# A decoder layer on one core: twelve row buffers and a shared sum in the last phase, list scatters moved in the first

## The chip, the cores and the metric

The kernel runs on one core of a Trainium2 chip. The number that counts is the device time of one execution in microseconds (us). Five engines work side by side, each with its own stream of instructions and tied to the others by semaphores: TensorE (PE in the profile, PEld its weight loads), VectorE (DVE), ScalarE (ACT), GpSimd (POOL) and SyncE (SP), which here only issues DMAs. DMAs run on sixteen DMA engines that all queues share.

## The reference

The input is x, 64 sequences of 64 tokens, so 4096 tokens of 256 features, and a context of the same shape. Three blocks follow each other, each adding to x:

```
x = x + attention_1(layernorm(x))            # per head: masked q k^T, times v, no softmax
x = x + attention_2(layernorm(x), context)   # 16x16 softmax over heads, per token
x = x + ffn(layernorm(x))                    # h + routed + shared
    h      = layernorm(x); r = rmsnorm(h)
    shared = silu(r @ sg) * (r @ su) @ sd
    routed = sum over the 4 best of 32 experts of weight_k * expert_k(r)
```

Each token is sent to four experts. An expert multiplies its rows by w13 (256 x 256), forms silu(g) * u, and multiplies by w2 (128 x 256). The result of a token is the residual (x, h and the shared part together) plus four expert rows, each times its weight.

## The kernel before

The 4096 tokens are cut into NT = 32 tiles of 128 tokens. `resid` holds all 32 tiles of the residual in on-chip memory from start to end. There are three phases.

**The pipeline.** It has 37 steps written out by `pipeline`. Each step handles six token tiles at different stages, named A0, A1, A2, T1, T2 and C for lags of 0 to 5 steps: the first attention is in A0 to A2, the second in A2 to T2, and C is the norm, the shared expert, the choice of the experts and the sending of the rows. The order of the work on each engine is written out by hand in the `step` function of that engine. In C, VectorE makes `y`, the normalized tile, which GpSimd adds to the residual (line 1283, semaphore `res_ok`). VectorE waits for that sum before it makes `pk` and adds the shared result (lines 1062 and 1064), and at the end of its step it writes `slot`, four destination rows per token (line 1101). GpSimd then issues four indirect DMAs that write the 128 rows to `expert_rows` (`enter_rows`, line 1268), and four more that write the token numbers to `token_lists` (`enter`, line 1275). In the same step it adds the output bias of the second attention to another tile (line 1286, stage A2), so its order in a step is: sum of y, sum of the bias, wait for `slot`, four row scatters, four list scatters. The sum of y of the next tile stands behind all eight.

**The experts.** After the pipeline a short plan gives `eid`, the expert of each of MT = 160 blocks of 128 rows. SP loads one block at a time into `xg` (line 440), TensorE flips it and multiplies it, ScalarE copies the expert's w13 for the next block (`stage`), and GpSimd scatters each block of results to `results` (line 1314) by token and choice. When all 160 scatters have landed it raises `rows_ready`.

**The last phase.** For each token tile n SP loads the four expert rows of 128 tokens, 512 KB (`load_tile3`, line 459), into one of four buffers `er`, which lie in the memory of `w2`. VectorE sums them in four instructions: line 1205 takes row 0 and the residual, line 1209 the rows 1 to 3, each a multiplication by a weight per token and an addition. The result goes to one of four buffers `fin` of 128 KB. SP waits for it, stores it to `out` (`finish`, line 468) and then issues the load of tile n + 4 into the buffer just freed. Both kinds of DMA are on SP's queue. Before VectorE writes `fin` again, it waits for the store of tile n - 4 (`out_done`). ScalarE copies the four weights of a tile to `wcol` (line 874). `token_tiles` runs the first four tiles written out and the other 28 in a loop of seven turns.

Of the kernel before, what the change touches and what calls it, by code (L numbers as in the profile page):

```python
# [45 lines left out]
def decoder_layer_kernel(nc, a, out):  # L46
# [24 lines left out]
    with ExitStack() as ctx:  # L71
# [6 lines left out]
        def sem(name):  # L78
# [133 lines left out]
        wcol = sb("wcol", [P, 2, TOPK])  # L212
# [15 lines left out]
        gap_all = v_flat[:, 3 * P:3 * P + NT * TOPK].rearrange("p (t k) -> p t k", k=TOPK)  # L228
        hot = c_t[:].rearrange("p b k t -> p (b k t)")[:, 0:EC * MT].rearrange("p (c t) -> p c t", c=EC)
# [6 lines left out]
        er = prod.rearrange("p b (k d) -> p b k d", k=TOPK)  # L236
# [28 lines left out]
            cidx_ok spare_ok rows_ready again_col again_in again_out wcol_ok part_ok fin_ok""".split()  # L265
# [83 lines left out]
        def token_tiles(eng, step):  # L349

            for q in range(4):
                step(Step(eng, 0, q, 4))
            with eng.Fori(1, NT // 4) as turn:
                for q in range(4):
                    step(Step(eng, turn, q, 4))
# [14 lines left out]
        def _(sp):  # L370
# [87 lines left out]
            def load_tile3(n, buf):  # L458
                sp.dma_start(er[:, buf, :, :], choices[bass.ds(n * P, P)]).then_inc(er_in[buf], 16)

            sp.wait_ge(s["rows_ready"], 1)
            for buf in range(4):
                load_tile3(buf, buf)

            def finish(st):
                sp.wait_ge(s["fin_ok"], st.done(0))
                gate(sp, s["tick"])
                sp.dma_start(out_d[bass.ds(st.n * P, P), :], fin[:, st.q, :]).then_inc(out_done[st.q], 16)
                if not st.fixed or st.n + 4 < NT:
                    load_tile3(st.n + 4, st.q)  # L470

            with sp.Fori(0, NT // 4 - 1) as turn:
                for q in range(4):
                    finish(Step(sp, turn, q, 4))
            for n in range(NT - 4, NT):
                finish(Step(sp, n // 4, n % 4, 4))
# [247 lines left out]


        @block.scalar
        def _(act):
# [143 lines left out]

            def step3(st):
                st.wait("fin_ok", 2)
# [3 lines left out]
            token_tiles(act, step3)  # L877
# [512 lines left out]
```

## Time and profile before

| What | us |
| --- | --- |
| Three runs: median (lowest to highest) | 1020.39 (1015.22 to 1020.46) |
| The profiled execution's own time | 1020.43 |
| Its span in the profile | 1018.6 |
| Busy in the span: PE | 863.3 (85%) |
| PEld | 728.5 (72%) |
| DVE | 734.9 (72%) |
| ACT | 500.2 (49%) |
| POOL | 459.1 (45%) |

The time of an execution is the span plus 1.8 us around it. The busy shares are averages over phases with different limits: the pipeline runs up to about 690 us, the experts up to about 947, the last phase from there to the end, where PE does nothing and DVE is busy nearly all the time. So each part of the change is to be read in its own stretch. The chain of waits, followed back from the last instruction, shows in each stretch which engine set the pace.

### The profile page before, as it was taken

How to read it: one execution, taken by the hardware profiler on the slowest of the kernel's cores; microseconds unless marked ns; L12 is line 12 of the kernel's file. 1: busy time of each engine (PE TensorE's matmuls, PEld its weight loads, DVE VectorE, ACT ScalarE, POOL GpSimd, SP SyncE). 2: the span in 40 equal slices, each digit the busy share in tenths (PEclk: the TensorE clock that was granted, in tenths of full speed). 3: DMA queues.
4: the chain of work that ended last, by engine and by line, in shares of the span. 5: the costliest groups of instructions: out<-in, count | busy, mean ns of one | idle time of the engine just before them, and what ended most of it. 6: DMA issues, size and time to landing. Idle time of an engine off the chain costs nothing.

```text
span 1018.6 us, 39309 instructions
## 1 busy us (share of the span) xinstructions
PE 863.3 (85%) x14715; PEld 728.5 (72%) x14715; DVE 734.9 (72%) x2231; ACT 500.2 (49%) x1478; POOL 459.1 (45%) x516
## 2 busy tenths in 40 slices
PE   2888988999999999999999997749999999999000
PEld 2666777777878788787787875538999999899000
DVE  3245877888888888888888887636666666565698
ACT  2444544555655656556565653214555555555000
POOL 4000334554545536455354554664666666566100
PEclk9888999999999999999999999558999999999555
DMA  9999664111111111111111122415555555554797
GB/s 316 427 422 416 199 153 153 49 35 31 47 35 44 39 30 50 35 44 38 31 50 34 44 66 64 126 44 143 172 171 168 172 172 172 159 170 151 259 319 267
DMA packets 82629, 140.50 MB, mean 138 GB/s; under 512 B 14097, under 2 KB 66961, under 8 KB 80401
## 3 DMA queue, kind: packets, MB, share of 16 engines
q1 hardware_dynamic: 59984, 65.55, 21.8%
q0 software_dynamic: 17920, 37.84, 10.9%
q10 hardware_dynamic: 4544, 34.64, 8.2%
q8 instruction: 121, 1.98, 1.0%
q14 instruction: 60, 0.48, 0.2%
HBM read 62.29 MB, written 75.69 MB: 135 GB/s over the span
## 4 chain that ended last, share of the span: by engine, by line
PE 65%; issue 12%; POOL 8%; DVE 8%; DMA 3%; ACT 2%; ACTq 1%; DVEq 0%; SPq 0%; another core or an unknown queue 0%; POOLq 0%
PE TA L509 9%; PE S L509 8%; POOL results L1314 6%; PE QQ L529 5%; PE QQ L538 5%; PE KK L538 5%; PE KK L518 4%; PE S L592 3%; PE QQ L708 3%; PE KK L708 3%; PE TB L574 3%; PE S L719 3%; DVE w L1209 3%; PE S L625 2%; PE QQ L504 2%
## 5 line engine op out<-in xcount | busy, mean ns | idle before, releaser
L1268 POOL DMA_INDIRECT expert_rows<-hrow,slot x128 | 124.0, 969 | 246.1 <-DVE slot L1101 205.9
L1314 POOL DMA_INDIRECT results<-v_s,rows_u x160 | 153.4, 959 | 104.4 <-issue 84.2
L1275 POOL DMA_INDIRECT token_lists<-tid,slot x128 | 125.5, 981 | 39.0 <-issue 39.0
L719 PE MATMUL S<-w,ao 128*128 x320 | 96.4, 383 | 0.3 <-DVE ao L1164 0.3
L708 PE MATMUL QQ<-kblk,pr_t 128*128 128x128 f32 x640 | 85.5, 277 | 1.3 <-DVE kblk L1159 1.3
L708 PE MATMUL KK<-kblk,v_t 128*128 128x128 f32 x640 | 84.9, 276 | 0.0
L708 PEld LDWEIGHTS QQ<-kblk,pr_t 128*128 128x128 f32 x640 | 78.6, 194 | 1.6 <-DVE kblk L1159 1.6
L708 PEld LDWEIGHTS KK<-kblk,v_t 128*128 128x128 f32 x640 | 78.2, 193 | 0.2
L529 PE MATMUL QQ<-pr_t,v_s 32*32 32x32 f32 x4096 | 61.1, 198 | 19.7 <-issue 10.5
L750 ACT COPY pr_t<-w 128x512 f32 x80 | 49.5, 618 | 54.8 <-issue 42.4
L529 PEld LDWEIGHTS QQ<-pr_t,v_s 32*32 32x32 f32 x4096 | 49.1, 109 | 35.8 <-issue 17.5
L518 PEld LDWEIGHTS KK<-w 32*32 32x32 f32 x4096 | 43.0, 106 | 41.9 <-issue 41.6
L750 ACT COPY v_t<-w 128x512 f32 x80 | 49.5, 619 | 41.4 <-issue 41.3
L1170 DVE COPY v_s<-S 128x256 f32<-128x256 f32 x160 | 66.5, 416 | 4.3 <-DMA results<-v_s,rows_u 3.7
L509 PE MATMUL TA<-w,c_t 128*128 128x512 f32 x128 | 68.0, 657 | 0.4 <-issue 0.4
L538 PEld LDWEIGHTS QQ<-xT,w 128*128 128x128 f32 x512 | 65.0, 199 | 2.6 <-ACT xT L750 0.8
L538 PE MATMUL QQ<-xT,w 128*128 128x128 f32 x512 | 65.2, 283 | 0.5 <-ACT xT L750 0.5
L538 PE MATMUL KK<-xT,w 128*128 128x128 f32 x512 | 62.7, 275 | 1.6 <-issue 1.2
L1286 POOL TENSOR_TENSOR resid<-resid,b_x 128x256 f32<-128x256 f32 x32 | 23.4, 732 | 84.8 <-ACT x1n L763 84.8
L538 PEld LDWEIGHTS KK<-xT,w 128*128 128x128 f32 x512 | 59.9, 192 | 1.9 <-issue 1.9
L1164 DVE TENSOR_TENSOR ao<-QQ,ao 128x128 f32<-128x128 f32 x80 | 23.3, 292 | 46.9 <-ACT ao L867 46.8
L1164 DVE TENSOR_TENSOR ao<-KK,ao 128x128 f32<-128x128 f32 x80 | 23.3, 292 | 46.5 <-ACT ao L867 46.4
(221 smaller groups left out, 2087.8 us busy)
## 6 DMA issues: line engine op xcount, KB each, us to landing
expert_rows<-resid ACTq DMA_DIRECT2D x16, 2048.0 KB, 32.7
soft<-expert_rows SPq DMA_DIRECT2D x160, 128.0 KB
w<-results SPq DMA_DIRECT2D x32, 512.0 KB, 4.7
w<-in_w SPq DMA_DIRECT2D x5, 2048.0 KB
c_t<-in_ctxT SPq DMA_DIRECT2D x32, 128.0 KB
out<-soft SPq DMA_DIRECT2D x32, 128.0 KB, 3.5
results<-v_s,rows_u POOLq DMA_INDIRECT x160
expert_rows<-hrow,slot POOLq DMA_INDIRECT x128
```

The lines of the kernel that those rows point to most:

```text
L509: last = mm(bank, lhs[:, k, :], w[:, k], start=(k == 0 and not biased), stop=(k == KC - 1))
L518: done = mm(KK[r, c * PADW:(c + 1) * PADW], q_t[r, c].rearrange("p h t -> p (h t)"), k_t[r, c].rearrange("p h t -> p (h t)"), start=True, ...
L529: done = mm(QQ[r, c * PADW:(c + 1) * PADW], v_s[r, st.par(T2), c, :], pr_t[r, c, :], start=True, stop=True)
L538: last = mm(bank[:, (f * KC + c) * P:(f * KC + c + 1) * P], w_f[:, n + f, k, c * P:(c + 1) * P], xT[:, k, :], start=(k == 0), stop=(k == K ...
L708: last = mm(bank[:, half * P:(half + 1) * P], stage[st.par(1)][:, k, half * FF:(half + 1) * FF], xgT[:, st.par(1), k, :], start=(k == 0), ...
L719: mm(S[:, st.par(2, 4), 0:D], ag[:, st.par(2), :], w2[:, bass.ds(e, 1), :].rearrange("p o d -> p (o d)"), start=True, stop=True).then_inc( ...
L750: nc.scalar.copy(dst_, src).then_inc(s[done], 1)
L1164: tt(ag[:, st.par(1), :], (QQ, KK)[st.par(1)][:, FF:2 * FF], sg[:, st.par(1), :], ALU.mult).then_inc(s["ag_ok"], 1)
L1170: nc.vector.tensor_copy(eo[:, st.par(2, 4), :], S[:, st.par(2, 4), 0:D]).then_inc(s["eo_ok"], 1)
L1268: gp.indirect_dma_start(out=expert_rows_d, out_offset=bass.IndirectOffsetOnAxis(ap=slot[:, st.par(C), k:k + 1], axis=0), in_=hrow[:, st.pa ...
L1275: gp.indirect_dma_start(out=list_d, out_offset=bass.IndirectOffsetOnAxis(ap=slot[:, st.par(C), k:k + 1], axis=0), in_=tid[:, st.par(C), k: ...
L1314: gp.indirect_dma_start(out=results_d, out_offset=bass.IndirectOffsetOnAxis(ap=rows_u[:, st.tile(SCATTER):st.tile(SCATTER) + 1], axis=0), ...
```

## The change

It has two parts that don't touch each other.

**Last phase.** `er` now has twelve buffers (`SLOTS`) and lies in the memory of `w13`. SP issues twelve loads at once, and from then on, as before, a store and then the load of a tile twelve further on. `fin` keeps its four buffers. Tiles 2, 5, 8, ... 29 (ten of the 32, `summed_by_pe`) are summed by TensorE: one matmul of the identity with the residual and four with a diagonal matrix of the weights of one choice, all into one bank. ScalarE makes the four diagonals of a tile ahead of time, and copies the sum to `fin`. VectorE sums the other 22. `wcol` is gone, the loops are written out.

**Pipeline.** GpSimd's order in a step is now: sum of y, the four list scatters of the tile before, sum of the bias, wait for `slot`, four row scatters. One more `enter` follows the last step.

```diff
+        dg = c_t[:].rearrange("p b k t -> p (b k t)").rearrange("p (b k t) -> p b k t", b=2, k=TOPK)
-        er = prod.rearrange("p b (k d) -> p b k d", k=TOPK)
+        SLOTS = 12
+        er = w13[:].rearrange("p e k f -> p (e k f)").rearrange("p (b k d) -> p b k d", k=TOPK, d=D)
+        slot_in = [(er_in[q], 0) for q in range(4)] + [(g_in[q], 16 * (MT // 4)) for q in range(4)]
+        slot_in += [(c_in[q], 16 * (NT // 4)) for q in range(4)]
+        def loaded(eng, n):
+            signal, before_ = slot_in[n % SLOTS]
+            eng.wait_ge(signal, before_ + 16 * (n // SLOTS + 1))
+        def summed_by_pe(n):
+            return n % 3 == 2
 @@ sync
-            for buf in range(4):
-                load_tile3(buf, buf)
-            def finish(st):
-                sp.wait_ge(s["fin_ok"], st.done(0))
-                sp.dma_start(out_d[bass.ds(st.n * P, P), :], fin[:, st.q, :]).then_inc(out_done[st.q], 16)
-                if not st.fixed or st.n + 4 < NT:
-                    load_tile3(st.n + 4, st.q)
+            for n in range(SLOTS):
+                load_tile3(n)
+            for n in range(NT):
+                if summed_by_pe(n):
+                    sp.wait_ge(s["fin_act"], pe_sums(n) + 1)
+                else:
+                    sp.wait_ge(s["fin_ok"], n - pe_sums(n) + 1)
+                sp.dma_start(out_d[n * P:(n + 1) * P, :], fin[:, n % 4, :]).then_inc(out_done[n % 4], 16)
+                if n + SLOTS < NT:
+                    load_tile3(n + SLOTS)
 @@ tensor
+            for n in filter(summed_by_pe, range(NT)):
+                m = pe_sums(n)
+                bank = (TA, TB)[m % 2]
+                loaded(pe, n)
+                if m >= 2:
+                    pe.wait_ge(s["fin_act"], m - 1)
+                mm(bank[:, 0:D], ident[:], resid[:, n, :], start=True, stop=False)
+                pe.wait_ge(s["dg_ok"], m + 1)
+                for k in range(TOPK):
+                    last = mm(bank[:, 0:D], dg[:, m % 2, k, :], er[:, n % SLOTS, k, :], start=False, stop=(k == TOPK - 1))
+                last.then_inc(s["sum_ps"], 1)
 @@ scalar
-                nc.scalar.copy(wcol[:, st.par(0), :], route[:, bass.ds(st.n, 1), 2, :].rearrange("p o k -> p (o k)")
-                               ).then_inc(s["wcol_ok"], 1)
+            def diagonals(n):
+                ...
+                for k in range(TOPK):
+                    last = A_(dg[:, m % 2, k, :], ident[:], ACT.Identity, scale=route[:, n, 2, k:k + 1])
+                last.then_inc(s["dg_ok"], 1)
+            diagonals(mine[0])
+            for n in mine:
+                if n + 3 < NT:
+                    diagonals(n + 3)
+                m = pe_sums(n)
+                act.wait_ge(s["sum_ps"], m + 1)
+                if n >= 4:
+                    act.wait_ge(out_done[n % 4], 16 * (n // 4))
+                copy(fin[:, n % 4, :], (TA, TB)[m % 2][:, 0:D], "fin_act")
 @@ vector
+            for n in range(NT):
+                if summed_by_pe(n):
+                    continue
+                rows, w = er[:, n % SLOTS], route[:, n, 2, :]
+                loaded(v, n)
+                if n >= 4:
+                    v.wait_ge(out_done[n % 4], 16 * (n // 4))
+                stt(part[:, 0, :], rows[:, 0, :], w[:, 0:1], resid[:, n, :], ALU.mult, ALU.add).then_inc(s["part_ok"], 1)
+                ...
 @@ gpsimd
             def step(st):
                 if st.on(C):
                     st.wait("y_ok", C)
                     tt(row(st, C), row(st, C), y[:], ALU.add).then_inc(s["res_ok"], 1)
+                if st.on(C + 1):
+                    enter(st, C + 1, range(TOPK))
                 if st.on(A2):
                     st.wait("x1n_ok", A2)
                     tt(row(st, A2), row(st, A2), b_x[:, 3, :], ALU.add).then_inc(s["bo_ok"], 1)
                 if st.on(C):
                     ...
                     st.wait("slot_ok", C)
                     gate(g, s["tick"])
                     enter_rows(st, range(TOPK))
-                    enter(st, range(TOPK))
             pipeline(g, step)
+            enter(Step(g, STEPS // 2, STEPS % 2), C + 1, range(TOPK))
```

## Rows read from the trace of the kernel before

**Rows 1.** The windows (busy us per engine, PEclk, DMA share, GB/s), by stretch.

```profile
523.00:541.00 18.00, 17.94 (x409) 14.70 (x399) 15.92 (x49) 10.81 (x35) 9.23 (x10) 1.00 0.13 40
...
636.00:690.00 54.00, 31.27 (x471) 22.84 (x471) 27.71 (x112) 11.18 (x34) 32.48 (x36) 0.53 0.29 86
...
951.00:952.00 1.00, 0.00 (x0) 0.00 (x0) 0.88 (x2) 0.00 (x0) 0.00 (x0) 0.50 1.03 414
951.00:1016.00 65.00, 0.00 (x0) 0.00 (x0) 59.82 (x128) 5.80 (x30) 0.00 (x0) 0.50 0.92 309
```

**Rows 2.** Timeline of POOL, one late pipeline step (start, us, engine, line; idle before).

```profile
530.08 0.96 POOL L1268 DMA_INDIRECT expert_rows<-hrow,slot  x1 [0.30 <-issue]
...
536.23 0.74 POOL L1283 TENSOR_TENSOR resid<-resid,y 128x256 f32<-128x256 f32 x1
536.91 0.74 POOL L1286 TENSOR_TENSOR resid<-resid,b_x 128x256 f32<-128x256 f32 x1
544.15 0.98 POOL L1268 DMA_INDIRECT expert_rows<-hrow,slot  x1 [6.50 <-DVE slot L1101]
```

**Rows 3.** Timeline of DVE and PE in full steps: mask_h, its reader, the shared sum.

```profile
520.42 0.37 DVE L1048 TENSOR_REDUCE mask_h<-oh 128x32 bf16<-128x128 f32 x1
521.25 0.18 PE L641 MATMUL TB<-mask_h,before 128*128 128x32 bf16 x1
...
539.81 0.41 DVE L1064 TENSOR_TENSOR resid<-resid,TB 128x256 f32<-128x256 f32 x1
```

**Rows 4.** The tile top: one line of it (ns min/median/max, first and last start).

```profile
L1036 DVE TENSOR_SCALAR dl<-top x32: 208/794/802, 107.3 to 672.3; 128x4 f32<-128x4 f32 x32
```

**Rows 5.** Timeline of DVE and POOL where the pipeline drains.

```profile
631.13 0.29 DVE L1062 TENSOR_TENSOR pk<-oh,TB 128x128 f32<-128x128 f32 x1 [0.94 <-POOL resid L1283]
...
644.26 0.79 DVE L1040 CAST topf<-topi 128x4 f32<-128x4 uint32 x1
644.93 0.73 POOL L1283 TENSOR_TENSOR resid<-resid,y 128x256 f32<-128x256 f32 x1
645.08 0.74 DVE L1042 TENSOR_TENSOR oh<-expert_row,topf 128x128 f32<-128x128 f32 x1
...
672.63 0.16 DVE L1040 CAST topf<-topi 128x4 f32<-128x4 uint32 x1
672.83 0.29 DVE L1042 TENSOR_TENSOR oh<-expert_row,topf 128x128 f32<-128x128 f32 x1
673.86 0.19 PE L642 MATMUL TB<-seen,ones_h 128*128 128x32 bf16 x1
675.34 0.29 DVE L1062 TENSOR_TENSOR pk<-oh,TB 128x128 f32<-128x128 f32 x1 [1.74 <-POOL resid L1283]
```

**Rows 6.** The chain of waits (start, us, what) where the last phase begins.

```profile
947.51 3.55 DMA w<-results
951.08 0.50 DVE w L1205
...
953.05 0.49 DVE w L1205
```

**Rows 7.** Timeline of DVE and SP, the end of the last phase.

```profile
1014.28 0.48 DVE L1205 SCALAR_TENSOR_TENSOR w<-w,wcol,resid 128x256 f32<-128x256 f32 x1
1015.84 0.48 DVE L1209 SCALAR_TENSOR_TENSOR soft<-w,wcol 128x256 f32<-128x256 f32 x1
```

**Rows 8.** DMA issues of SP's queue (KB each, us from issue to landing).

```profile
w<-in_wk SPq DMA_DIRECT2D x1, 256.0 KB, 3.8
...
w<-in_WvT SPq DMA_DIRECT2D x1, 256.0 KB, 7.0
```

**Rows 9.** The tile out: the time from issue to landing.

```profile
DMA to landing us min/median/max: 1.7/3.5/4.2
```

**Rows 10.** TensorE at the lower clock, and ScalarE, for the sizes nearest to the new ones.

```profile
647.45 2.08 PE L509 MATMUL S<-W_o,attT 128*128 128x256 f32 x4
...
940.45 0.28 ACT L867 ACTIVATE ao<-QQ 128x128 f32<-128x128 f32 x1 [0.28 <-PE QQ L708]
```

More of the change, by code:

```diff
@@ L347, in row_tiles, with pe_sums @@
                 step(Step(eng, n // UNROLL, n % UNROLL, UNROLL, MT))
[L349 to L355, printed above, removed]
+        slot_in = [(er_in[q], 0) for q in range(4)] + [(g_in[q], 16 * (MT // 4)) for q in range(4)]
[5 more added lines that the diff above has]
+            return n % 3 == 2
+        def pe_sums(n):
+            return n // 3
         def heads(flat):
@@ L456, in _, with load_tile3 @@
                 feed(Step(sp, n // UNROLL, n % UNROLL, UNROLL, MT))
[L458 to L459 removed]
+            def load_tile3(n):
+                sp.dma_start(er[:, n % SLOTS, :, :], choices[n * P:(n + 1) * P]).then_inc(slot_in[n % SLOTS][0], 16)
             sp.wait_ge(s["rows_ready"], 1)
[L462 to L476 removed]
+            for n in range(SLOTS):
[8 more added lines that the diff above has]
+                    load_tile3(n + SLOTS)
             for n in range(4):
@@ L1195, in _ @@
                 tt(cidx[:], cb[:], number[:], ALU.add).then_inc(s["cidx_ok"], 1)
-            def step3(st):
-                b = st.par(0)
-                rows = er[:, st.q]
-                v.wait_ge(er_in[st.q], st.dma(0, 4))
-                st.wait("wcol_ok", 0)
-                if st.on(4):
-                    v.wait_ge(out_done[st.q], st.dma(4, 4))
-                stt(part[:, 0, :], rows[:, 0, :], wcol[:, b, 0:1], row(st, 0), ALU.mult, ALU.add).then_inc(s["part_ok"], 1)
+            parts = 0
+            for n in range(NT):
[6 more added lines that the diff above has]
+                stt(part[:, 0, :], rows[:, 0, :], w[:, 0:1], resid[:, n, :], ALU.mult, ALU.add).then_inc(s["part_ok"], 1)
                 for k in range(1, TOPK):
-                    v.wait_ge(s["part_ok"], st.n * (TOPK - 1) + k)
-                    to = part[:, k, :] if k < TOPK - 1 else fin[:, st.q, :]
-                    stt(to, rows[:, k, :], wcol[:, b, k:k + 1], part[:, k - 1, :], ALU.mult, ALU.add
+                    parts += 1
+                    v.wait_ge(s["part_ok"], parts)
+                    to = part[:, k, :] if k < TOPK - 1 else fin[:, n % 4, :]
+                    stt(to, rows[:, k, :], w[:, k:k + 1], part[:, k - 1, :], ALU.mult, ALU.add
                         ).then_inc(s["part_ok" if k < TOPK - 1 else "fin_ok"], 1)
-            token_tiles(v, step3)
         @block.gpsimd
@@ L1270, in enter_rows, with enter @@
                         in_=hrow[:, st.par(C), :], in_offset=None).then_inc(h_sent[st.par(C)], 16)
-            def enter(st, ks):
+            def enter(st, lag, ks):
                 for k in ks:
                     gp.indirect_dma_start(
-                        out=list_d, out_offset=bass.IndirectOffsetOnAxis(ap=slot[:, st.par(C), k:k + 1], axis=0),
-                        in_=tid[:, st.par(C), k:k + 1], in_offset=None).then_inc(sent[st.par(C)], 16)
+                        out=list_d, out_offset=bass.IndirectOffsetOnAxis(ap=slot[:, st.par(lag), k:k + 1], axis=0),
+                        in_=tid[:, st.par(lag), k:k + 1], in_offset=None).then_inc(sent[st.par(lag)], 16)
             def step(st):
@@ L1287, in step @@
                 if st.on(C):
-                    if st.fixed and st.n == C:
+                    if st.n == C:
                         g.wait_ge(z_in, 16 * FILLS)
```

10 lines of the change are left out of this document (5 added, 5 removed).

## The prediction

> **What bounds the kernel now.** First I read the windows, one stretch after the other, because the two parts of the change lie in different stretches [rows 1]. In a late step of the pipeline PE is busy 17.94 of 18 us: TensorE sets the pace there, and GpSimd stands idle 6.50 us before its scatters, until VectorE has written `slot` [rows 2]. So in the full steps GpSimd's order isn't on the path. Where the pipeline drains, PE is busy 31 of 54 us at a clock share of 0.53, and POOL 32 of 54: the stages go one after the other, and whoever waits there costs time. In the last phase PE does nothing, DVE is busy 59.82 of 65 us, and the DMA engines show 0.92 busy at 309 GB/s. Both are nearly full, which is what matters most below.
>
> Then the timelines of POOL and DVE in the drain [rows 5], and the chain at the start of the last phase: the loads go out at 947.51, the first has landed 3.55 us later, and from 951.08 on VectorE sums [rows 6]. Two tiles start at 951.08 and 953.05, 1.97 us apart; a tile of four instructions costs 1.965 us where no loop turn falls between. The last tile starts at 1014.28, its last instruction ends at 1016.32 [rows 7], and the span ends 2.27 us later with the store. 32 tiles in 65.24 us are 2.04 each.
>
> **Last phase: the work.** VectorE now has 22 tiles: 22 x 1.965 = 43.2 us instead of 65.2. If nothing else bound, the phase would get 22 us shorter. The wcol copies go and were beside other work. TensorE gets five matmuls of 128x256 a tile; at the lower clock, which it has here, four take 2.08 us [rows 10], so five take 2.6 us. ScalarE gets four 128x128 activations, 0.28 us each [rows 10], and one copy, for which I take 0.4: 1.5 us. Both are due once in three tiles, in which VectorE spends 3.9 us, so they cost nothing; the diagonals of the first tile are made while the first load is under way. If that cover were gone (period under 2.6 + 0.4 us), they would set the pace; nothing else lets the period fall there.
>
> **Last phase: the DMAs.** Bytes don't change: 32 loads of 512 KB and 32 stores of 128 KB. With the queue full of loads the rate was 414 GB/s [rows 1], a load then takes 524,288 / 414,000 = 1.27 us. A store at the same rate would take 0.32, so load and store together (a pair) at least 1.58 us. From above: 65 us at 309 GB/s make 2.12 us a pair, at a share of 0.92 that is 1.95 us of busy engines, but a packet that waits is counted in it too, as the shares over 1 suggest. I take 1.68, near the lower end, because the new queue is always full as in the 951 to 952 row, with 0.1 us for the store's smaller packets. Already 32 pairs are 54 us against VectorE's 43: DMA becomes the bound, and 22 us can't be had.
>
> What is more, stores and loads share one queue, and the four `fin` buffers stay. I take it that a queue is served in order. For it speak two loads of one size at the start, landing 3.8 us after their issue and, five issues further down SP's queue, 7.0 us [rows 8], and the store, which takes 1.7 us alone but 3.5 in the median, with the last tile's load ahead of it [rows 9]. Then, on the trace's own clock:
> - Twelve loads are issued from 947.51 on. The first lands at 951.06, the twelfth 11 x 1.27 later, at 965.0.
> - Tiles 0 to 3 are summed by about 957. Their stores stand behind all twelve loads. Store 0 lands at 965.0 + 0.4 + about 0.6 for the slowest of the DMA engines = 966.0. Tile 4 needs its `fin` buffer: VectorE waits from 957 to 966, 9 us for nothing. This is the new wait. Behind it on VectorE are all later tiles; ScalarE's copy of tile 5 waits likewise.
> - From there a pair goes every 1.68 us (VectorE would do a tile every 1.31), until load 31, which SP issues after store 19. It lands at 965.0 + 20 x 1.68 = 998.6.
> - Store 20 is behind load 31 and lands 1.0 us later, at 999.6. Only then can tile 24 be written. VectorE's tiles 24, 25, 27, 28, 30, 31 follow without a wait, 6 x 1.965 = 11.8 us, to 1011.4. With the 2.27 us at the end: 1013.7 instead of 1018.6, **4.9 us less**.
> In short, the end is 980.1 + 20 pairs: 1011.7 for 1.58, 1019.1 for 1.95. So the part gives between -6.9 and +0.5 us. The loads that run ahead are stored data that VectorE must still work off after the queue is empty.
>
> The Trainium skill (DMA: Bandwidth & Descriptors, Queues, rings and completion order) says that a DMA engine consumes the descriptors of a ring in order; by that rule the wait above is certain, and if it didn't hold, the second rival below would be the forecast. [rows 8, 9] agree with it, without a queue twelve deep among them.
>
> **Pipeline, full steps.** All ten instructions of GpSimd stay (two sums, eight scatters), in a new order. Counting on from the fourth row scatter at 530.08 [rows 2]: the sum of y starts 1.1 later, at 531.2 instead of 536.23; four list scatters follow at 1.26 us each, and the bias sum ends between 537.5 and 537.9 instead of 537.65. VectorE needs the sum of y at 539.81 [rows 3], so being 5 us early buys nothing there. The bias sum is needed three steps later, and `slot` comes 6.5 us after GpSimd is free. The tid and slot buffers are rewritten two steps later, a list scatter now one step; it is still in time. Value: 0 for some 27 full steps. There is a cost to bound: the small `dl` takes 0.79 us in the median, beside the sums, and 0.21 at least [rows 4], so a sum holds up VectorE's work on on-chip operands. It now may end 0.2 us later. `mask_h` ends at 520.79 and TensorE takes it at 521.25 [rows 3]: the 0.2 fits.
>
> **Pipeline, drain.** Here I go step by step [rows 5].
> - At 631.13 VectorE waited 0.94 us for the sum of y. That wait goes. But the bias sum of the same step now runs to about 632.0, across the small ones at 630.9 to 631.9 (`seen` and its neighbours), which may be held until then. Between 0 and 0.94; I take 0.
> - At 644.26 and 645.08 `topf` and `oh` took 0.79 and 0.74 us; undisturbed, at 672.63 and 672.83, 0.16 and 0.29. That is 1.08 us, next to the sum of y at 644.93. It moves to 640, where VectorE waits for TensorE anyway. The same pair of long ones stands once more, a step later. 2 x 1.08 = 2.16, of which at least 1.3 should show.
> - At 675.34 VectorE waited 1.74 us for the last sum of y; next it would wait for the matmul that starts at 673.86, so `pk` starts at about 674.0: 1.34 less.
> Sum: **3.5 us less**, between 2.2 and 4.4. What is late next is GpSimd itself: it has four row scatters, a sum and four list scatters per step, 10.9 us, and the steps are 13 to 15 us apart, so it keeps up; its row scatters still wait for `slot` alone. The list scatters of the last tile land with the same distance to the plan. All that follows shifts by the same.
>
> **The sum.** The profiled execution took 1020.43 us (span 1018.6), practically the median of 1020.39. 1020.43 - 3.5 - 4.9 = **1012.0 us**, with the bounds 1009.1 and 1018.7 as the forecast's own range. About 0.5% or 5 us is what can be told from no change.
>
> **The rivals.**
> - The mixed queue is slow (no gain in the last phase). If the busy share of 0.92 is real work, a pair is 1.95 us, and the last phase ends at 1019.1; with half or all of the drain's gain the time is 1017 to 1019. For it: the shares in [rows 1] leave little room. Against: the share would have to hold no waits. The Trainium skill (DMA: Bandwidth & Descriptors, Where 436 GB/s comes from) gives about 358 GB/s as the HBM limit per core; by that a pair would be 1.83 us and the end of the phase 1016.7. The trace's 414 GB/s doesn't agree with it. 15 in 100.
> - Stores don't wait behind loads. Then VectorE never waits for `fin`, DMA alone bounds: load 31 at 998.6, one tile and the store after it, 998.6 + 2.0 + 2.3 = 1002.9, 15.7 less; time 1001.2. Against it are [rows 8, 9], but neither is twelve deep. 15 in 100.
> - Slower: the two sums of GpSimd, once side by side, now hold up VectorE twice in each full step. A hold costs 0.79 - 0.21 = 0.58 us [rows 4]. VectorE is busy 15.92 of 18 us [rows 1], so it decides only if the hold sits ahead of `mask_h` and moves it by more than the some 0.3 us to spare before TensorE; then TensorE waits in each of 27 steps, up to 27 x 0.58 = 15.7 us: 1012.0 + 15.7 = 1027.7. Against: the first sum moves to where VectorE runs on TensorE's results. 8 in 100.
> - The drain's gain doesn't come, as another engine holds each step: 1015.5. 6 in 100.
>
> **How the numbers follow.** The forecast has 56 in 100. Faster by over 0.5% (under 1015.3) are most of the forecast (0.50) and the stores that don't wait (0.15), with a little of the drain case: 0.67. Within 0.5%: the slow queue, the rest of the forecast and of the drain case: 0.25. Slower: 0.08. The range of 1001 to 1019 takes in both ends of the pair's cost and the second rival's centre; it leaves out its lower half and the slower case, under 2 in 10.
>
> **What would show it.** In the profile after: VectorE idle for some 9 us from about 953 to 962 (3.5 earlier than on the old clock) before the tile that comes after tile 3, released by a DMA of out; stores whose time to landing is above 6 us in the median, against 3.5; a DMA share near 1 until loads end, and then six VectorE tiles without a wait. In the drain: no wait of `pk` for POOL, `topf` at 0.16. It is wrong if VectorE's waits are for loads (then the queue is slow or doesn't keep order), if the PE gaps in the full steps grow, or if the last phase is under 56 us from the first load's issue.

## The result

The changed kernel takes 1001.25 us (median of 4 runs, 1000.86 to 1009.27) against 1017.81 us (4 runs, 1010.31 to 1020.46) for the one before on the same chip. The ratio is 0.9875, with a 95% interval of 0.9833 to 0.9918. Measured once more beside other kernels it was 0.9886 (0.9855 to 0.9917). So the change gains 1.1 to 1.2%, some 12 us. Forecast were 1012.0 us, 8.4 less than the profiled execution of before, and a range of 1001 to 1019. The measured time lies inside that range by a quarter of a microsecond, which is luck as much as foresight: executions of one kernel differ by up to 10 us here. As a ratio the forecast was 0.9917, at the upper end of both intervals.

The profiled execution of the changed kernel took 1001.04 us, with a span of 999.4. Against before's span of 1018.6 that is 19.2 us less, more than the 12 that the ratios give. Cut at four landmarks (the first row scatter of the fifth tile from the end, where the drain begins, that of the last tile, the first load of the last phase, the end), the two traces differ like this:

| Stretch | before | after | difference | forecast |
| --- | --- | --- | --- | --- |
| up to the drain's first row scatter | 618.73 | 610.98 | -7.75 | 0 |
| drain | 59.11 | 55.52 | -3.6 | -3.5 |
| plan and experts | 269.67 | 268.34 | -1.3 | 0 |
| last phase, first load's issue to the end | 71.1 | 64.6 | -6.5 | -4.9 |

The drain is near its forecast, and the last phase gained more than forecast. The -1.3 says nothing: plan and experts take between 267.8 and 269.7 us in all fourteen traces, with either order. The -7.75 was not forecast at all. The experiments ask what it is, and whether the mechanism claimed for the last phase is the real one.

### The profile page after: what moved, and what is told of

The parts are those of the page before. It is cut to its first block, busy times and chain, and to the rows that moved or that the text cites. A ratio compares the mean times of both kernels' runs of the same rounds, so it can differ in the third digit from the quotient of the medians.

```text
span 999.4 us, 39097 instructions
## 1 busy us (share of the span) xinstructions
PE 890.6 (89%) x14815; PEld 749.1 (75%) x14815; DVE 719.0 (72%) x2191; ACT 510.0 (51%) x1496; POOL 460.0 (46%) x516
## 4 chain that ended last, share of the span: by engine, by line
PE 76%; issue 7%; DVE 5%; DMA 4%; POOL 3%; ACT 2%; ACTq 1%; SPq 0%; another core or an unknown queue 0%; DVEq 0%; POOLq 0%
PE TA L511 9%; PE S L511 8%; PE QQ L710 5%; PE KK L710 5%; PE QQ L540 5%; PE QQ L531 5%; PE KK L540 5%; PE S L721 5%; PE KK L520 4%; POOL results L1342 3%; PE TB L576 3%; PE S L594 3%; DMA out<-soft 2%; PE TB L506 2%; PE S L627 2%
## 5 line engine op out<-in xcount | busy, mean ns | idle before, releaser
L531 PE MATMUL QQ<-pr_t,v_s 32*32 32x32 f32 x4096 | 57.7, 198 | 15.2 <-DVE pr_t L978 7.3
L531 PEld LDWEIGHTS QQ<-pr_t,v_s 32*32 32x32 f32 x4096 | 48.1, 109 | 28.7 <-issue 12.7
L520 PE MATMUL KK<-w 32*32 32x32 f32 x4096 | 51.6, 196 | 8.5 <-issue 8.5
```

The costliest lines, as they stand in the source:

```text
L520: done = mm(KK[r, c * PADW:(c + 1) * PADW], q_t[r, c].rearrange("p h t -> p (h t)"), k_t[r, c].rearrange("p h t -> p (h t)"), start=True, ...
L531: done = mm(QQ[r, c * PADW:(c + 1) * PADW], v_s[r, st.par(T2), c, :], pr_t[r, c, :], start=True, stop=True)
```

## The profile after

**The last phase.** The windows of the changed kernel (busy us per engine, PEclk, DMA share, GB/s), to be set beside [rows 1]:

```profile
941.00:942.00 1.00, 1.00 (x2) 0.83 (x3) 0.93 (x3) 0.00 (x0) 0.00 (x0) 0.50 1.01 410
935.00:998.00 63.00, 33.76 (x100) 22.95 (x100) 41.52 (x88) 13.10 (x42) 0.00 (x0) 0.74 0.85 331
970.00:982.00 12.00, 8.92 (x26) 5.93 (x26) 9.22 (x20) 3.47 (x12) 0.00 (x0) 0.75 1.04 410
986.00:998.00 12.00, 1.04 (x5) 0.57 (x3) 10.61 (x23) 0.75 (x2) 0.00 (x0) 0.65 0.23 77
```

DVE is busy 41.5 us in place of 59.8, as 22 tiles instead of 32 should be. The DMA share is 0.85 over the phase, lower than before's 0.92, but that is an average over two stretches. From 939 to 982 it is 1.03 to 1.04 at 408 to 412 GB/s: the DMA engines are full, with loads alone and with loads and stores mixed. From 986 on, when the loads have landed, it is 0.23, and VectorE is busy 10.61 of 12 us. So the phase is bound by the DMA engines first and by VectorE at its end. The timeline of VectorE shows why it has so much left to do there (start, us, line; idle before and what ended it):

```profile
942.30 0.48 DVE L1232 SCALAR_TENSOR_TENSOR w<-w,route,resid 128x256 f32<-128x256 f32 x1
...
952.94 0.49 DVE L1232 SCALAR_TENSOR_TENSOR w<-w,route,resid 128x256 f32<-128x256 f32 x1 [8.59 <-DMA out<-soft]
...
985.38 0.48 DVE L1232 SCALAR_TENSOR_TENSOR w<-w,route,resid 128x256 f32<-128x256 f32 x1 [1.11 <-DMA out<-soft]
...
987.34 0.48 DVE L1232 SCALAR_TENSOR_TENSOR w<-w,route,resid 128x256 f32<-128x256 f32 x1
...
995.18 0.48 DVE L1232 SCALAR_TENSOR_TENSOR w<-w,route,resid 128x256 f32<-128x256 f32 x1
...
996.73 0.48 DVE L1237 SCALAR_TENSOR_TENSOR soft<-w,route 128x256 f32<-128x256 f32 x1
```

Tile 3 is done at 944.35. Tile 4 waits 8.59 us, and what ends the wait is a DMA of out: the store of tile 0, which stands behind twelve loads. At the end, tiles 24 to 31 but for 26 and 29 follow each other every 1.96 us without a wait, 985.38 to 997.21. Both were forecast. They belong together: while VectorE stands, the DMA engines work on at full rate, and the rows that they bring are what VectorE has to sum after the last load. The table of waits (us in total, times, longest) says the same of the whole phase:

```profile
ACT soft L764 <- DMA out<-soft: 29.7, 8, 7.5
DVE w L1232 <- DMA out<-soft: 15.0, 8, 8.6
...
DVE w L1232 <- DMA w<-results: 7.4, 1, 7.4
```

VectorE waits for loads once, for the first. All its other waits are for stores. In between, the first VectorE tiles of successive triples start at 960.89, 965.67, 970.44, 975.22, 980.26 and 985.38: mostly 4.78 us for three pairs, 1.593 per pair of load and store. The last two are 5.04 and 5.12; from tile 4 (952.94) to tile 24 (985.38) the mean is 1.62 per pair. The shares of TensorE and ScalarE are off the path: per tile PE is busy (14.0 + 12.7 + 4.5 + 3.4) / 10 = 3.5 us and ACT 4 x 0.39 + 0.37 = 1.9, once in 4.78 us.

The DMA issues of the same stretch (KB each, median us to landing), against the 3.5 of [rows 9]:

```profile
w<-results SPq DMA_DIRECT2D x32, 512.0 KB, 5.3
out<-soft SPq DMA_DIRECT2D x32, 128.0 KB, 4.2
```

**The drain.** DVE's timeline, to be set beside [rows 5]:

```profile
636.06 0.16 DVE L1066 CAST topf<-topi 128x4 f32<-128x4 uint32 x1
636.26 0.29 DVE L1068 TENSOR_TENSOR oh<-expert_row,topf 128x128 f32<-128x128 f32 x1
637.64 0.29 DVE L1088 TENSOR_TENSOR pk<-oh,TB 128x128 f32<-128x128 f32 x1 [0.62 <-PE TB L644]
...
664.01 0.29 DVE L1088 TENSOR_TENSOR pk<-oh,TB 128x128 f32<-128x128 f32 x1 [0.59 <-PE TB L644]
```

`topf` and `oh` are short, `pk` no longer waits for POOL but for TensorE, and the wait is 0.6 us where it was 1.74.

**The full steps.** PE is busy 17.92 of 18 us, as before. But a step, from a tile's first row scatter to the next tile's, mostly lasts 17.76 us, and 17.89 before. That was not forecast.

## The experiments

They all change one thing in the changed kernel, or do one part of it alone. One table holds what the traces show. "Step" is the usual length of a full step, "drain" and "last phase" as above; the ratio is to the kernel before, with its interval.

| Kernel | ratio | step | drain | last phase |
| --- | --- | --- | --- | --- |
| before | 1 | 17.89 | 59.1 | 71.1 |
| changed | 0.9875 (0.9833 to 0.9918) | 17.76 | 55.5 | 64.6 |
| changed, again | 0.9886 (0.9855 to 0.9917) | 17.76 | 55.0 | 64.7 |
| GpSimd's order alone | 0.9952 (0.9921 to 0.9982) | 17.76 | 55.1 | 70.8 |
| last phase alone | 0.9959 (0.9936 to 0.9982) | 17.89 | 58.2 | 66.5 |
| 12 rows, 12 results | 0.9786 (0.9751 to 0.9822) | 17.76 | 55.4 | 55.2 |
| 6 rows, 4 results | 0.9848 (0.9809 to 0.9887) | 17.76 | 55.4 | 61.6 |
| 6 rows, 12 results | 0.9816 (0.9771 to 0.9862) | 17.76 | 55.4 | 58.2 |
| 12 and 12, VectorE alone | 0.9945 (0.9910 to 0.9981) | 17.76 | 55.4 | 68.9 |
| 12 and 4, stores on GpSimd | 0.9948 (0.9915 to 0.9981) | 17.76 | 55.0 | 69.7 |
| 12 and 12, stores on GpSimd | 0.9836 (0.9778 to 0.9894) | 17.76 | 55.6 | 62.6 |
| bias sum ahead of the lists | 0.9865 (0.9833 to 0.9897) | 17.93 | 56.4 | 65.6 |
| one list scatter ahead of y's sum (two runs) | 0.9841 (0.9787 to 0.9895) | 17.68 | 55.4 | 64.7 |
| 12 and 12, bias ahead of the lists | 0.9746 (0.9714 to 0.9778) | 17.93 | 55.4 | 55.1 |

### The two parts apart

GpSimd's order alone: in the kernel before, `enter` (the list scatters) of the tile before moved ahead of the bias sum. The parity of the buffers and one `enter` behind the last step follow from it and are left out here.

```diff
+                if st.on(C + 1):
+                    enter(st, C + 1, range(TOPK))
                 if st.on(A2):
@@
-                    enter(st, range(TOPK))
```

> The kernel before with GpSimd's new order alone (the list scatters of a tile one step later, behind the sum of y and ahead of the bias sum); the last phase is that of before. Theory 1: the order acts only where the pipeline drains, and the 7.8 us that the changed kernel is ahead at the first drain scatter (610.98 against 618.73) are differences between executions. Then the span is 3.6 us under before's, ratio about 0.9965, the drain (first drain scatter to its end) takes 55.5 instead of 59.1 us and the pipeline ahead of it 618.7 as before. Theory 2: the order also makes the full steps faster, by some 0.13 us each and by fewer long steps. Then the first drain scatter stands at about 611, the span is 9 to 12 us shorter, ratio 0.989 to 0.991. Theory 3: the gain ahead of the drain comes from the other part (the code of TensorE and VectorE is laid out anew); then the result is that of theory 1, and the kernel with the last phase alone carries it.

The last phase alone: the changed kernel with GpSimd's lines as they were before.

> The changed kernel with GpSimd's order of before; the last phase (twelve row buffers, ten tiles summed by TensorE and ScalarE) is the new one. Last phase from the first load's issue to the span's end: 64.6 us, as in the changed kernel (71.1 before). Theory 1 (the order acts only in the drain, the rest is between executions): 6.5 us faster than before, ratio 0.9936, first drain scatter at about 618. Theory 2 (the order carries the full steps): the same here, 6.5 us, and the other kernel of this pair 9 to 12 us. Theory 3 (the new code of the last phase changes the steps of the pipeline): first drain scatter at about 611 and 14 us faster, ratio 0.986.

And the changed kernel once more:

> The changed kernel once more, for its size against before on one chip with the others. If the parts add up (the pipeline part alone gave 0.9952, the last phase alone 0.9959), the ratio is 0.991 and the steady steps of the pipeline take 17.76 us, the last phase 64 to 67 us from the first load's issue. If the first measurement of 0.9875 holds, the two parts help each other by some 3 us.

The drain behaves as theory 1 says: 55.1 us with the new order and 58.2 without. But the order also makes the full steps faster, and this is the clear part of theory 2: 17.76 us in every trace with the changed kernel's order, 17.89 in both traces with the old one, with the last phase new or old. Theory 3 falls with it. 0.13 us in the 25 steps or so ahead of the drain are 3.3 us. With 3.6 from the drain the order gives 6.9; the timed 0.9952 is 4.8 us, with an interval from 1.8 to 8. So the timing fits 6.9, but would also fit the drain alone: that the 3.3 are real rests on the steps of the traces.

The rest of the -7.75 is no effect of the change. The drain's first row scatter stands at 618.73 and 616.45 in the two traces with the old order, and in nine with the changed kernel's order between 609.36 and 622.16, 613.9 in the mean. The means differ by 3.7 us, about what the steps give, though two traces are few for such a spread. The spread comes from single long steps, mostly of 18 to 19 us, that stand in every trace in other numbers; what makes them long isn't worked out here. So the profiled pair overstates the gain, and the ratios are to be believed: 0.9952 x 0.9959 = 0.9911, and the whole gave 0.9886 and 0.9875, whose intervals hold 0.9911. Nothing shows that the parts help each other.

### Where 0.13 us of a full step comes from

Set side by side from one `osq` matmul, the PE timelines of a steady step agree within 0.02 us up to one group of 64 matmuls of 32x32, the second half of `weighted` (second attention, scores times values). From there on they are 0.12 to 0.15 apart. The group in the kernel with the last phase alone (old order), with POOL around it:

```profile
529.19 0.96 POOL L1301 DMA_INDIRECT token_lists<-tid,slot  x1 [0.30 <-issue]
530.00 0.97 PE L531 MATMUL QQ<-pr_t,v_s 32*32 32x32 f32 x64
530.46 0.95 POOL L1301 DMA_INDIRECT token_lists<-tid,slot  x1 [0.30 <-issue]
```

And with GpSimd's order alone (new order):

```profile
525.63 0.74 POOL L1283 TENSOR_TENSOR resid<-resid,y 128x256 f32<-128x256 f32 x1
526.53 0.98 POOL L1275 DMA_INDIRECT token_lists<-tid,slot  x1 [0.17 <-issue]
526.69 0.85 PE L529 MATMUL QQ<-pr_t,v_s 32*32 32x32 f32 x64
```

The same matmuls take 0.97 us in one and 0.85 in the other. Two kernels vary GpSimd's order once more. Bias sum ahead of the lists:

```diff
-                if st.on(C + 1):
-                    enter(st, C + 1, range(TOPK))
                 if st.on(A2):
                     st.wait("x1n_ok", A2)
                     tt(row(st, A2), row(st, A2), b_x[:, 3, :], ALU.add).then_inc(s["bo_ok"], 1)
+                if st.on(C + 1):
+                    enter(st, C + 1, range(TOPK))
```

> The changed kernel with the bias sum directly behind the sum of y and the four list scatters behind both. Theory 1 (in the full steps only the place of the list scatters or of the sum of y behind the row scatters counts): steady steps of 17.76 us as in the changed kernel, dl and topf both short (0.21 and 0.15 us) since no sum of GpSimd runs beside them, and the time within 2 us of the changed kernel. Theory 2 (the gain per step comes from the two sums standing apart): steady steps of 17.89 us and 3 us slower. Drain: y's sum starts as early as in the changed kernel, so about 55.5 us or up to 1 less, as the holds go.

One list scatter ahead of the sum of y:

```diff
+                if st.on(C + 1):
+                    enter(st, C + 1, range(1))
                 if st.on(C):
                     st.wait("y_ok", C)
...
                 if st.on(C + 1):
-                    enter(st, C + 1, range(TOPK))
+                    enter(st, C + 1, range(1, TOPK))
```

> The changed kernel with one of the four list scatters moved ahead of the sum of y: rows, one list scatter, sum of y, three list scatters, bias sum. Theory 1 (the groups of 64 matmuls of 32x32 take 0.75 us alone and up to 0.97 while a scatter of GpSimd is under way): the second half of line 531 takes 0.97 us again and the steady steps 17.89 us, as in the old order, although the sum of y stays early. Theory 2 (the sum of y beside or ahead of other work makes the difference): 0.85 us and 17.76 us as in the changed kernel.

In the second, both numbers missed in both theories: the group took 0.75 us and the step 17.68. Its timeline:

```profile
525.09 0.96 POOL L1301 DMA_INDIRECT token_lists<-tid,slot  x1 [0.30 <-issue]
525.92 0.75 PE L531 MATMUL QQ<-pr_t,v_s 32*32 32x32 f32 x64
...
526.08 0.74 POOL L1311 TENSOR_TENSOR resid<-resid,y 128x256 f32<-128x256 f32 x1
...
526.99 0.98 POOL L1301 DMA_INDIRECT token_lists<-tid,slot  x1 [0.17 <-issue]
```

A scatter was issued 0.83 us before the group, and no list scatter of this kernel landed in under 2.2 us, so it was under way; its instruction even runs 0.13 us into the group. Yet the group is at its shortest. So it is not any scatter under way that counts, as theory 1 had it.

What counts is a scatter instruction that begins. The traces of ten kernels show 647 such groups between 250 and 580 us (the halves of `weighted` and of `scores`). Of 190 with no scatter instruction beside their first 0.75 us, 9 take over 0.80 us; of 457 with one, 270 do. Where the instruction begins parts these 457 nearly without exception: in 277 one begins between 0.3 us before the group and 0.7 us into it, and 269 of them take over 0.80 us; in the other 180 only the end of one lies beside the group, and 1 does. (The two limits are fitted to these groups.) The three timelines above fit: a scatter begins 0.46 us into the group of 0.97, 0.16 ahead of the group of 0.85, and neither near the group of 0.75. Inside the group of 0.97 two neighbouring matmuls start 0.19 us apart, at the time when the scatter begins; in the group of 0.75 none are over 0.04 apart. The first half of `weighted` has such a beginning in all four orders and takes 0.97 to 1.00 in each. The other groups of a step last the same in all four orders, within 0.02 us. Why the beginning of a scatter costs small matmuls 0.1 to 0.2 us, no run here shows.

In the first kernel, with the bias sum ahead, the second half of `weighted` also takes 0.75, but TensorE starts the first half 0.24 us later, and a step is 17.93 us: longer, as theory 2 said, though not for its reason. The trace shows where the 0.24 come in. VectorE's `mx`, which reads the scores that TensorE has just made, starts 0.36 us after the step's first `osq` matmul in place of 0.12 in the other orders, and a list scatter begins just ahead of it:

```profile
533.28 0.96 POOL L1301 DMA_INDIRECT token_lists<-tid,slot  x1 [0.30 <-issue]
533.45 0.69 DVE L1098 TENSOR_REDUCE mx<-KK 128x16 f32<-128x512 f32 x1 [0.68 <-PE KK L520]
```

From there on VectorE is 0.24 later, up to `qf`, for which the program of TensorE waits before `weighted`, and TensorE's start moves by the same 0.24. So the full step isn't bound by TensorE alone: here the way through VectorE has no time to spare. That the scatter delays `mx` is likely, but not shown. Against the longer step, this order has few long ones: its drain begins at 609.09, the earliest of all traces. Its total is no different from the changed kernel's: 0.9865 against 0.9886.

### The buffers of the last phase

Twelve result buffers in place of four, everything else as changed (`stored` is a list with a semaphore for each result buffer, and the count at which it stands before the first store):

```diff
-        fin = xg
+        FIN = 12
+        fin = w13[:].rearrange("p e k f -> p (e k f)")[:, 12 * TOPK * D:16 * TOPK * D].rearrange("p (b d) -> p b d", d=D)
...
-                if n >= 4:
-                    v.wait_ge(out_done[n % 4], 16 * (n // 4))
+                if n >= FIN:
+                    v.wait_ge(stored[n % FIN][0], stored[n % FIN][1] + 16 * (n // FIN))
```

> The changed kernel with twelve result buffers (fin) in place of four, in memory of w13 that the twelve row buffers leave free; stores and loads stay on one queue in the same order. Theory 1 (the stores stand behind twelve loads in an ordered queue, and the four result buffers hand that delay to VectorE): the wait of 8.6 us before tile 4 goes, VectorE and TensorE run ahead until the loads stop them, and the six tiles at the end without a wait shrink; worked out in steps with 1.27 us per load and 0.32 per store the last phase ends 9 to 10 us sooner: time about 0.990 of the changed kernel, 0.978 of before. Theory 2 (the DMA engines are full anyway, so the result buffers only move the wait): within 1 us of the changed kernel, and VectorE waits for loads instead for as long.

This is theory 1 with its size: 9.4 us less in the last phase, a ratio of 0.9786 where 0.978 was expected. The window and the waits of this kernel, the waits in a fence of their own:

```profile
937.00:989.00 52.00, 30.42 (x100) 22.52 (x100) 41.58 (x88) 13.11 (x42) 0.00 (x0) 0.82 1.02 398
```

```profile
PEld TA L736 <- DMA w<-results: 19.9, 5, 11.1
PE TA L736 <- DMA w<-results: 17.8, 5, 10.7
...
DVE w L1235 <- DMA w<-results: 12.6, 7, 7.5
```

The DMA share is 1.02 over the phase, against 0.85, and VectorE no longer waits for a store at all: 7.5 of its 12.6 us are the first load, the rest short waits for later ones. The DMA engines aren't faster than with four buffers, 410 GB/s between 940 and 982. What is gone is the time after the last load: VectorE has kept up with the loads, and its last tile starts at 986.66, 50.7 us after the first load's issue, in place of 60.3. The stores land later than before (10.6 us in the median), but nothing waits for them.

Six row buffers in place of twelve (`SLOTS = 6`), four result buffers:

> The changed kernel with six row buffers in place of twelve, four result buffers as there. Theory 1 (ordered queue, each store stands behind as many loads as there are row buffers less the tiles in work): store 0 lands after six loads, near 8 to 9 us after the first issue, VectorE's first wait for a result buffer falls from 8.6 to about 1 us, and the last tiles come sooner because the last load is issued behind store 25, not 19: the last phase ends about 6 us sooner than with twelve, time about 0.994 of the changed kernel. Theory 2 (more row buffers keep the queue full and only help): equal or up to 3 us slower than the changed kernel, as SP's issues come later.

```profile
DVE w L1232 <- DMA out<-soft: 11.8, 12, 1.6
DVE w L1232 <- DMA w<-results: 7.3, 1, 7.3
```

The long wait is gone, none is over 1.6 us, and fewer row buffers do make the last phase shorter. But it gains 3.0 us, half of the 6 expected: the waits come back as many short ones. A triple of tiles now takes 5.14 us (960.75 to 986.44 is five of them), 1.71 per pair, and the phase moves 348 GB/s between 937 and 997. The DMA share is 1.02 to 1.04 from 941 to 984 here too, but at 378 to 397 GB/s; why less than 410, no run shows. In the timed ratio (0.9848 against 0.9886) the gain can't be told from none.

Six row buffers and twelve result buffers:

> Six row buffers with twelve result buffers. Theory 1 (what counts is that the queue is never empty and that stores' delay isn't handed on; depth beyond that brings nothing): 56 to 58 us from the first load's issue, within 2 us of twelve and twelve (55.2). Theory 2 (twelve row buffers are needed to keep the DMA engines full): over 60 us, near the 61.6 us of six row buffers with four result buffers.

58.2 us, 3 more than with twelve rows and 3.4 less than with four results. That lies between the two theories, 0.2 above the range of theory 1: most of the time is had without depth, but twelve row buffers are worth 3 us where the results don't hold VectorE up. With twelve rows the change had left more (9.4 us) in the result buffers than it gained in this phase (6.5).

VectorE alone, with twelve and twelve (`summed_by_pe` returns False; what TensorE and ScalarE do in this phase is left out):

> Twelve row buffers and twelve result buffers, but VectorE alone sums all 32 tiles; TensorE's and ScalarE's part of the last phase is left out. Theory: with the stores out of the way VectorE sets the pace, 32 x 1.965 = 62.9 us, with 3.5 ahead and 2.3 behind 68.7 from the first load's issue: 13 us slower than with the shared sum and twelve result buffers (55.2), 4 slower than the changed kernel, 2 to 3 faster than the last phase of before (71.1). If the buffers alone bring the gain, it stays within 3 us of 55.2.

68.9 us where 68.7 was expected. DVE has no wait left in the phase but the 7.5 us for its first load. So the shared sum is worth 13.7 us once the stores are out of the way. The 2.2 us under before's 71.1 are no gain of the buffers: in the kernel before, VectorE waited for no store in this phase, and 0.3 us in all for later loads. They come from the loop that is now written out, 1.965 us a tile in place of 2.04. More buffers without the shared sum bring nearly nothing, and the shared sum with four result buffers lost 9.4 of its 13.7 us.

### The stores on a queue of their own

The stores go to GpSimd's queue, which has nothing else to do by then:

```diff
@@ sync
-                sp.dma_start(out_d[n * P:(n + 1) * P, :], fin[:, n % 4, :]).then_inc(out_done[n % 4], 16)
@@ gpsimd
+            for n in range(NT):
+                if summed_by_pe(n):
+                    g.wait_ge(s["fin_act"], pe_sums(n) + 1)
+                else:
+                    g.wait_ge(s["fin_ok"], n - pe_sums(n) + 1)
+                gp.dma_start(out_d[n * P:(n + 1) * P, :], fin[:, n % 4, :]).then_inc(out_done[n % 4], 16)
```

> The changed kernel with its 32 stores issued on GpSimd's queue in place of SyncE's; twelve row buffers and four result buffers stay. Theory 1 (what delays the stores is the order of one queue: twelve loads stand ahead of each): a store now lands some 2 us after its issue, VectorE's wait of 8.6 us before tile 4 goes, and the last phase is bound by the DMA engines as with twelve result buffers (55 us from the first load's issue in place of 64.6): 8 to 10 us faster than the changed kernel. Theory 2 (the sixteen engines are full, and a store waits for its share whatever queue it is on): landing times stay near 10 us early in the phase, the wait stays, and the time is within 2 us of the changed kernel.

Expected were 8 to 10 us less, and it was 5 more: 69.7 in place of 64.6. Half of theory 1 holds. The wait before tile 4 fell from 8.59 to 2.23 us:

```profile
956.68 0.48 DVE L1230 SCALAR_TENSOR_TENSOR w<-w,route,resid 128x256 f32<-128x256 f32 x1 [2.23 <-DMA out<-soft]
```

So the order of the one queue did cause it. But beside a queue full of loads a store needs 5.2 us in the median to land, and four buffers pass that on again: 1.96 for the sum, 0.5 for the issue and 5.2 are 7.7 us over four buffers, one tile every 1.9. Tiles 4 to 24 start from 956.68 to 994.98, 1.92 apart. The Trainium skill (DMA: Bandwidth & Descriptors, Queues, rings and completion order) has a DMA engine take turns between the queues that hold work for it, a packet at a time; the 5.2 us fit that, as they lie between the 2.0 of a store with no load under way and the 10.6 behind loads on one queue, but no run tests it.

And there is a second cost, at the end. The rows of DMA share and GB/s in forty slices from 1004 to the span's end at 1014.7:

```profile
DMA  0947700067000002910000000000000000000000
GB/s 0 352 138 245 245 0 0 0 230 260 0 0 0 0 0 107 352 31 0 0 0 0 0 0 0 0 0 0 0 0 0 0 0 0 0 0 0 0 0 0
```

The last bytes move 18 slices in, at 1008.8. The program ends 5.9 us later, with nothing under way. From the last store's issue (1007.12) to the end it is 7.5 us; on SyncE's queue, from the end of the last sum to the end of the span, 2.2. This cost is the whole loss: from the first load's issue to the end of the last sum it is 61.9 us here and 62.4 in the changed kernel. The first cost only keeps the gain away.

To tell the two costs apart, twelve result buffers with the stores on GpSimd's queue:

> Twelve row buffers, twelve result buffers, the stores on GpSimd's queue. It asks why the stores on their own queue with four result buffers took 69.8 us from the first load's issue in place of 64.6. Theory A (on its own queue a store takes 5.2 us to land beside the loads; sum, issue and landing of 7.5 us over four result buffers allow one tile per 1.9 us): with twelve result buffers that bound goes, and the last phase takes 55 to 58 us, 12 to 15 less than with four. Theory B (GpSimd's issues or two queues side by side are slow in themselves): it stays above 65 us.

62.6 us, 7.1 less: the landing time no longer reaches VectorE, whose waits are now all for loads. What it misses of theory A's 55 to 58 is the end again: the last store is issued at 992.88 and the span ends at 1000.4, 7.5 us later. Without the extra 5.3 it would be 57.3. Theory B's 65 was not reached. So the price of the second queue is the landing beside loads, which buffers cover, and an end of the same length in both kernels, which they don't.

### The best of both

Twelve and twelve, with the bias sum ahead of the lists:

> Twelve row and twelve result buffers with GpSimd's order sum of y, sum of the bias, list scatters. If the parts add: steady steps of 17.93 us with few long ones, drain near 55 us, last phase 55.2 us, ratio to before 0.976 to 0.979, no different from twelve result buffers with the changed kernel's order (0.9786).

992.75 us, ratio 0.9746 (0.9714 to 0.9778), a little below the expected 0.976 to 0.979, which the interval overlaps; step, drain and last phase are as expected. The two kernels with twelve row and twelve result buffers, the shared sum and all DMAs on SyncE's queue (992.48 and 992.75 us) are the fastest of all, faster than the changed kernel by about 1%. Their ratios (0.9786 and 0.9746) have intervals that overlap, so the order can't be called better, only not worse.

## Why the prediction came out as it did

- **The queue is served in order, and four result buffers hand the delay to VectorE.** Right, and it was the step on which most hung. Forecast 9 us from about 953 to 962; measured 8.59, from 944.35 to 952.94 (the phase starts 12.67 earlier, not 3.5). Twelve result buffers took it away, and the second queue all but 2.23 us of it.
- **The pair of load and store.** The mechanism was right, this term was mis-sized: 1.68 us taken, 1.593 measured where the steps are regular and 1.62 in the mean of the 20. The lower bound of 1.58, from the 414 GB/s in [rows 1], was almost exact, and the 0.1 us that I added for the store's smaller packets isn't there. The 20 pairs took 32.44 us from tile 4 to tile 24 where 33.6 were forecast, 1.2 less; the other 0.4 are the first wait, which was 8.59 and not 9. Together they are the 1.6 between -4.9 and -6.5.
- **The six tiles without a wait at the end.** Right: 11.8 us, 985.38 to 997.21, and the DMA share near 1 until the loads end was there too.
- **TensorE and ScalarE at no cost.** Right, though sized low: 3.5 and 1.9 us per tile for 2.6 and 1.5. The cover of 4.78 us holds both.
- **Stores above 6 us in the median.** Wrong: 4.2, with a longest of 12.0. Only the first ones stand behind twelve loads. After them SyncE issues a load only behind a store, which waits for a sum, which waits for a buffer. So about three pairs are under way from then on (a load lands in about 5 us, a pair takes 1.6), enough to keep the DMA engines full, but never twelve. That is why VectorE's long wait comes once.
- **The full steps are worth nothing.** This is the step that failed. It looked at who waits for GpSimd, and rightly found nobody. But TensorE has hardly a gap there (17.92 of 18 us), and a group of its small matmuls gets longer where a scatter instruction begins; the new order moved such a beginning from the middle of the second half of `weighted` to just ahead of it, 0.13 us less in each step, some 3.3 us in all. The chain of waits can't show that, since nothing waits. The groups' durations could: before has 0.97 us for `weighted` and 0.75 for `scores`, both 64 matmuls of 32x32.
- **The drain.** The mechanism was right: `topf` at 0.16, no wait of `pk` for POOL. The sum too, -3.5 forecast, -3.6 in the profiled pair, 55.0 to 55.6 us in the nine traces with this order, but its closeness is in part luck. By steps the four gains are 0.5, 0.8, 1.2 and 1.2 us where 0, twice 1.08 and 1.34 were forecast, and the other trace with the old order takes 58.2, not 59.1.
- **The rivals.** The slow mixed queue falls with 1.593 us a pair. Stores that don't wait fall with the 8.59 us, though their time of 1001.2 is the one measured: the number came from elsewhere. Two sums apart that stall TensorE: `dl` is indeed held still (0.85 us in the median), but the usual step got shorter. The drain's gain that doesn't come falls with 55.0 to 55.6 us.
- **The sum.** By the measured terms, 3.3 + 3.6 + 6.5 = 13.4 us; the second ratio gives 11.6, with an interval from 8.4 to 14.7. The forecast's 8.4 lacks the 3.3 of the full steps and the 1.6 of the last phase. Taking it from one profiled execution added to the miss in absolute time: the median of before was 1017.8 in this set and 1013.5 to 1018.9 in the others.

## What to carry to other kernels

When loads are issued far ahead on the queue that also carries the stores, the first stores wait for all of them. The wait that follows costs nothing while the DMA engines are full; it comes back after the last load, as tiles that are in memory but not yet summed. So count the result buffers, too, against that delay: here twelve results with the twelve rows were worth 9.4 us, more than the whole gain of the last phase with four. And read a DMA share by stretches, as an average hides a full queue with an idle end. Last, an engine that is the bound can get slower or faster by what other engines do, with no wait to show it: compare the durations of equal instructions at different places of a step.

## What the runs showed of the hardware that I had not expected

- A group of 64 matmuls of 32x32 takes 0.75 us, and mostly 0.85 to 1.0 where a scatter instruction of GpSimd begins inside it or up to 0.3 us ahead (269 of 277 over 0.80, against 10 of 370 without such a beginning). A scatter instruction that only ends beside the group costs nothing. The cause stays open.
- A program whose last DMA is issued by GpSimd ended 5.9 us after the last byte had moved; 7.5 us from the last issue to the end, in both kernels of this kind. No trace here shows what that time is.
- Loads and stores mixed in one full queue moved 655,360 bytes in 1.593 us, 411 GB/s: as fast as loads alone (412 between 939 and 953, 414 in [rows 1]). Twelve and twelve buffers held 398 GB/s over 52 us.
